# Causal attention: query groups of 256 instead of 384, two heads in one bank, the mask added in PSUM

## What was changed

A group has 256 queries (two tiles of 128), 17 groups for each image instead of 11. One bank now holds two heads, 2 x 256 columns, filled by two matmuls and read by one instruction of VectorE or ScalarE. On the diagonal a third kind of matmul adds -2^40 above the diagonal, in the same accumulation (identity times a triangle in bfloat16); VectorE's masked maximum and GpSimd's selection go. The last group of an image, which has one real token, takes 16 columns through scores, exponentials and values. Scores and maxima are sent in pairs, matmul by matmul. The rows of maxima have two buffers and two semaphores; the exponentials have four slots of four heads instead of three. The pacing has new constants.

```diff
-        negw = late([P, GW])
-        MXB = late([P, 2, UN, NG])
-        mB = late([P, UN])
-        mstr = late([P, 2, UN, 2], F16)
-        MT = late([2 * NH, GW], F16)
+        tri = late([P, 2, P])
+        tri16 = late([P, 2, P], BF16)
+        QW = 2 * P
+        NQ = -(-NT // 2)
+        UQ = 2 * NH
+        MXB = late([P, 2, UQ, NQ])
+        mB = late([P, UQ])
+        mstr = late([P, 2, UQ, 2], F16)
+        MT = late([2 * NH, 2, QW], F16)
         mw = late([P, 6])
         mrow = late([2, P])
-        PB = A0[:, 0:2 * UN * GW].bitcast(F32).rearrange("p (k n) -> p k n", k=UN)
-        masked = A2[:, 0:2 * UN * GW].bitcast(F32).rearrange("p (k n) -> p k n", k=UN)
-        obr = sb("obr", [P, TPG, NH])
+        SLOTS = 4
+        PB = A0[:, 0:2 * SLOTS * NH * QW].bitcast(F32).rearrange("p (s k n) -> p s k n", s=SLOTS, k=NH)
+        obr = sb("obr", [P, 2, NH])
...
-        order = [(0, g) for g in range(NG)] + [(1, g) for g in reversed(range(NG))]
-
-        before = [UN * sum(g + 1 for _, g in order[:i]) for i in range(GT + 1)]
-        UNITS = before[GT]
-        KT = UNITS // NH
-        group_of = [i for i in range(GT) for _ in range(before[i + 1] - before[i])]
+        b_mr = [sem("b_maximum_rows_%d" % k) for k in range(2)]
+
+        order = [(0, g) for g in range(NQ)] + [(1, g) for g in reversed(range(NQ))]
+        GB = len(order)
+
+        q_tiles = lambda g: min(2, NT - 2 * g)
+        q_cols = lambda g: QW if q_tiles(g) == 2 else 16
+        running = lambda counts: [sum(counts[:i]) for i in range(len(counts) + 1)]
+        e_before = running([2 * (2 * g + q_tiles(g)) for _, g in order])
+        m_before = running([2 * (g + 1) * q_tiles(g) for _, g in order])
+        EU, MU = e_before[GB], m_before[GB]
+        group_of_e = [i for i in range(GB) for _ in range(e_before[i + 1] - e_before[i])]
+        group_of_m = [i for i in range(GB) for _ in range(m_before[i + 1] - m_before[i])]
         def paced(exp_time, max_time, lead):
             at, t = [], 0.0
-            for n in range(UNITS):
-                t = max(t, max_time * before[group_of[n] + 1] + lead)
-                at.append(min(int(t / max_time) + 4, UNITS))
-                t += exp_time
+            for n in range(EU):
+                g = order[group_of_e[n]][1]
+                t = max(t, max_time * m_before[group_of_e[n] + 1] + lead)
+                at.append(min(int(t / max_time) + 3, MU))
+                t += exp_time * q_cols(g) / QW
             return at
-        ahead = paced(0.40, 0.47, 10.0)
-        turned_at = [min(before[m + 1] + 3, UNITS) for m in range(GT)]
-        exps_before_turn = [sum(a < turned_at[m] for a in ahead) for m in range(GT)]
-        FIN = 11
-        maxima_before_fin = [ahead[before[i + 1] + FIN] if i + 1 < GT else UNITS for i in range(GT)]
+        ahead = paced(0.50, 0.60, 12.0)
+        TURN, FIN, KEEP, PVL = 6, 7, 1, 4
+        turned_at = [min(m_before[m + 1] + TURN, MU) for m in range(GB)]
+        exps_before_turn = [sum(a < turned_at[m] for a in ahead) for m in range(GB)]
+        maxima_before_fin = [ahead[e_before[i + 1] + FIN] if e_before[i + 1] + FIN < EU else MU for i in range(GB)]
...
             for i, (b, g) in enumerate(order):
                 sp.wait_ge(b_mc, i + 1)
-                for p in range(2):
-                    for y in range(2):
-                        k = 2 * p + y
-                        sp.dma_start(QB[y * D + KP:y * D + KR, p, (b * NG + g) * GW:(b * NG + g + 1) * GW],
-                                     MT[2 * k:2 * k + 2, :]).then_inc(b_mr, 16)
+                q0 = b * NP + g * QW
+                w = q_tiles(g) * P
+                for y in range(2):
+                    for p in range(2):
+                        k = 2 * y + p
+                        sp.dma_start(QB[y * D + KP:y * D + KR, p, q0:q0 + w], MT[2 * k:2 * k + 2, i % 2, 0:w]).then_inc(b_mr[i % 2], 16)
...
-            def qk(n):
-                i = group_of[n]
+
+            def qk(n, p):
+                i = group_of_e[n]
                 b, g = order[i]
-                j, p, y = (n - before[i]) // NH, n // 2 % 2, n % 2
-                lo = max(j - g * TPG, 0) * P
-                if n >= 3:
+                j, y = (n - e_before[i]) // 2, n % 2
+                lo, hi = max(j - 2 * g, 0) * P, q_cols(g)
+                q0 = b * NP + g * QW
+                if p == 0 and n >= 3:
                     pe.wait_ge(b_ex, n - 2)
-                nc.tensor.matmul(PS[:, n % 3, lo:GW], KB[half(y, KR), b * NP + j * P:b * NP + (j + 1) * P],
-                                 QB[half(y, KR), p, (b * NG + g) * GW + lo:(b * NG + g + 1) * GW], start=True, stop=True).then_inc(b_s2, 1)
-
-            def mx(n):
-                m = group_of[n]
+                edge = j >= 2 * g
+                ins = nc.tensor.matmul(PS[:, n % 3, p * QW + lo:p * QW + hi], KB[half(y, KR), b * NP + j * P:b * NP + (j + 1) * P],
+                                       QB[half(y, KR), p, q0 + lo:q0 + hi], start=True, stop=not edge, skip_group_check=True)
+                if edge:
+                    w = min(hi - lo, P)
+                    ins = nc.tensor.matmul(PS[:, n % 3, p * QW + lo:p * QW + lo + w], ident16[:, :], tri16[:, 1, 0:w],
+                                           start=False, stop=True, skip_group_check=True)
+                if p == 1:
+                    ins.then_inc(b_s2, 1)
+
+            def mx(n, p):
+                m = group_of_m[n]
                 b, g = order[m]
-                jj, k = (n - before[m]) // UN, n % UN
-                a, p, y = k // NH, k // 2 % 2, k % 2
-                w = GW if jj < g else (a + 1) * P
-                at = ((b * NG + g) * TPG + a) * P
-                if n >= 3:
+                r = n - m_before[m]
+                kb, a, y = r // (2 * q_tiles(g)), r // 2 % q_tiles(g), n % 2
+                edge = kb == g
+                w = (a + 1) * P if edge else QW
+                at, k0 = b * NP + g * QW + a * P, b * NP + kb * QW
+                if p == 0 and n >= 3:
                     pe.wait_ge(b_s1f, n - 2)
-                nc.tensor.matmul(PS[:, 3 + n % 3, 0:w], QB[half(y, KP), p, at:at + P],
-                                 KB[half(y, KP), b * NP + jj * GW:b * NP + jj * GW + w], start=True, stop=True).then_inc(b_s1, 1)
+                ins = nc.tensor.matmul(PS[:, 3 + n % 3, p * QW:p * QW + w], QB[half(y, KP), p, at:at + P], KB[half(y, KP), k0:k0 + w],
+                                       start=True, stop=not edge, skip_group_check=True)
+                if edge:
+                    ins = nc.tensor.matmul(PS[:, 3 + n % 3, p * QW + a * P:p * QW + w], ident16[:, :], tri16[:, 0, :],
+                                           start=False, stop=True, skip_group_check=True)
+                if p == 1:
+                    ins.then_inc(b_s1, 1)
             def pv(t):
-                i = group_of[t * NH]
+                i = group_of_e[2 * t]
                 b, g = order[i]
-                j = t - before[i] // NH
-                u, lo = j % TPG, max(j - g * TPG, 0) * P
-                pe.wait_ge(b_ex, (t + 1) * NH)
-                if j >= g * TPG:
-                    pe.wait_ge(b_sel, i * UN + NH * (u + 1))
+                j = t - e_before[i] // 2
+                lo, hi = max(j - 2 * g, 0) * P, q_cols(g)
+                pe.wait_ge(b_ex, 2 * t + 2)
                 if j == 0 and i:
                     pe.wait_ge(b_ot, i)
                 for k in range(NH):
-                    h, y = 2 * (k % 2) + k // 2, k % 2
-                    ins = nc.tensor.matmul(PS[32 * h:32 * h + HD + 1, 6, lo:GW], VB[:, b * NT + j, y, :], PB[:, NH * u + k, lo:GW],
+                    ins = nc.tensor.matmul(PS[32 * k:32 * k + HD + 1, 6, lo:hi], VB[:, b * NT + j, k // 2, :], PB[:, t % SLOTS, k, lo:hi],
                                            start=(j == 0), stop=True, skip_group_check=True)
                 ins.then_inc(b_pv, 1)
+
+            shared = [(0, 0)]
...
-            diagonal = lambda t: t - before[group_of[t * NH]] // NH >= TPG * order[group_of[t * NH]][1]
+                    maxima_done(maxima_sent[0])
+
             next_pv = 0
-            for n in range(UNITS):
-                i = group_of[n]
-                maxima(ahead[n])
-                if n == before[i]:
-                    pe.wait_ge(b_mr, 64 * (i + 1))
-                qk(n)
-                if next_pv * NH + (9 if diagonal(next_pv) else 7) == n:
+            for n in range(EU):
+                i = group_of_e[n]
+                maxima(ahead[n] - 1)
+                if n == e_before[i]:
+                    pe.wait_ge(b_mr[i % 2], 64 * (i // 2 + 1))
+                paired = maxima_sent[0] < ahead[n]
+                for p in range(2):
+                    qk(n, p)
+                    if paired:
+                        mx(maxima_sent[0], p)
+                if paired:
+                    maxima_sent[0] += 1
+                    maxima_done(maxima_sent[0])
```

(217 more changed lines are left out.)

1 line of the change is left out of this document (removed).

## The computation

```python
q = (h @ wq.T).reshape(Bx, Tx, NH, HD).transpose(0, 2, 1, 3)      # NH = 4, HD = 16
k = (h @ wk.T).reshape(Bx, Tx, NKV, HD).transpose(0, 2, 1, 3)     # NKV = 2
v = (h @ wv.T).reshape(Bx, Tx, NKV, HD).transpose(0, 2, 1, 3)
q = q * cos + _rotate_half(q) * sin
k = k * cos + _rotate_half(k) * sin
k = jnp.repeat(k, NREP, axis=1)
v = jnp.repeat(v, NREP, axis=1)
scores = jnp.einsum('bhtd,bhsd->bhts', q, k) / jnp.sqrt(jnp.float32(HD))
causal = jnp.tril(jnp.ones((Tx, Tx), dtype=bool))
scores = jnp.where(causal[None, None], scores, jnp.float32(-1e+30))
att = jax.nn.softmax(scores, axis=-1)
y = jnp.einsum('bhts,bhsd->bhtd', att, v).transpose(0, 2, 1, 3).reshape(Bx, Tx, Cx)
x = x + y @ wo.T
```

## Where the time went without the edit

| | before |
|---|---|
| time, median of 3 (lowest to highest) | 3413.68 us (3410.17 to 3415.89) |
| the profiled execution: time, span | 3416.39 us, 3414.5 us |
| TensorE busy, share of the span | 2616.8 us, 77% |
| VectorE (DVE) busy | 2075.4 us, 61% |
| ScalarE (ACT) busy | 1481.5 us, 43% |
| GpSimd (POOL) busy | 569.1 us, 17% |
| mean granted TensorE clock | 0.815 |
| maxima of whole blocks (L809), first and last start | 1216.2 us, 2210.7 us |

### Profiler output for the unedited kernel

One profiled execution on the slowest core, in us unless ns is written; L12 is line 12 of the kernel. 1 busy time (PEld: TensorE's weight loads), 2 busy tenths in 40 slices (PEclk: granted clock), 3 DMA queues, 4 the chain that ended last, 5 costly groups with the idle time before them and its releaser, 6 DMA issues.

```text
span 3414.5 us, 53936 instructions
## 1 busy us (share of the span) xinstructions
PE 2616.8 (77%) x15908; PEld 1071.5 (31%) x15908; DVE 2075.4 (61%) x4295; ACT 1481.5 (43%) x3130; POOL 569.1 (17%) x867
## 2 busy tenths in 40 slices
PE   5379999999999488888888988884599996644160
PEld 1134444444443322222222222233244442322150
DVE  7755555555553777777877777616666667783014
ACT  3235454444445545565566667643233333212020
POOL 5201111111111000000000000038300000221526
PEclk9579999999999767888888889755699997665585
DMA  1100000000000000000000000000000000000213
GB/s 42 50 0 0 0 0 0 0 0 0 0 0 0 38 1 1 1 1 1 1 1 1 1 1 1 1 22 9 1 0 0 0 0 24 0 0 7 44 37 44
DMA packets 49139, 28.52 MB, mean 8 GB/s; under 512 B 43758, under 2 KB 45388, under 8 KB 48620
## 3 DMA queue, kind: packets, MB, share of 16 engines
q1 hardware_dynamic: 43996, 20.39, 2.4%
q0 software_dynamic: 5008, 6.40, 1.1%
HBM read 15.60 MB, written 12.13 MB: 8 GB/s over the span
## 4 chain that ended last, share of the span: by engine, by line
PE 65%; DVE 14%; issue 8%; POOL 6%; ACT 5%; DMA 1%; SPq 1%; DVEq 0%; POOLq 0%; ACTq 0%; PEldq 0%
PE PS L636 10%; PE PS L1910 8%; PE PS L1893 8%; PE PS L621 7%; PE PS L1901 7%; PE PS L609 5%; PE PS L1020 4%; PE PS L1025 3%; DVE A L809 3%; PE PS L1038 3%; ACT A L722 3%; POOL A L2059 2%; POOL XN L1645 2%; POOL expert_rows L1639 2%; PE PS L1795 1%
## 5 line engine op out<-in xcount | busy, mean ns | idle before, releaser
L722 ACT ACTIVATE A<-PS 128x384 f32<-128x384 f32 (+2 forms) x1584 | 630.4, 477 | 377.8 <-PE PS L609 376.4
L809 DVE TENSOR_REDUCE A<-PS 128x1 f32<-128x384 f32 x1320 | 648.4, 549 | 173.4 <-PE PS L621 167.9
L2210 DVE TENSOR_REDUCE A<-PS 128x384 f32 x726 | 393.0, 556 | 364.0 <-PE PS L1901 333.6
L2025 ACT ACTIVATE A<-PS,A 128x384 f32<-128x384 f32 x726 | 410.5, 581 | 353.7 <-PE PS L1893 336.1
L621 PE MATMUL PS<-A 48*128 48x384 f16 (+2 forms) x1584 | 455.7, 373 | 40.3 <-DVE A L809 28.4
L609 PE MATMUL PS<-A 50*128 50x384 f16 (+2 forms) x1584 | 427.4, 359 | 43.7 <-ACT A L722 41.0
L636 PE MATMUL PS<-A 128*17 128x384 f32 (+2 forms) x3168 | 375.4, 552 | 16.3 <-ACT OT L734 16.3
L1901 PE MATMUL PS<-A 128*128 (+1 forms) x1452 | 365.6, 338 | 9.1 <-DVE A L2210 6.5
L1893 PE MATMUL PS<-A 128*128 (+1 forms) x1452 | 364.1, 338 | 3.8 <-ACT A L2025 3.8
L1910 PE MATMUL PS<-A 128*64 128x384 f32 x1452 | 295.5, 503 | 0.0
L2066 POOL TENSOR_TENSOR A<-XN,valid 128x192 f32 (+1 forms) x242 | 122.2, 509 | 883.5 <-PE PS L1910 770.4
(11 more groups left out here) (367 smaller groups left out, 2752.5 us busy)
## 6 DMA issues: line engine op xcount, KB each, us to landing
expert_rows<-zeros POOLq DMA_DIRECT2D x1, 3072.0 KB, 10.6
A<-expert_rows SPq DMA_DIRECT2D x4, 768.0 KB, 9.3
expert_outputs<-A SPq DMA_DIRECT2D x8, 320.0 KB
tokens_scratch<-A SPq DMA_DIRECT2D x1, 2048.0 KB, 6.3
H<-tokens_scratch SPq DMA_DIRECT2D x2, 992.0 KB
A<-in_xpad SPq DMA_DIRECT2D x1, 1584.0 KB, 9.0
A<-A SPq DMA_DIRECT2D x88, 1.5 KB
A<-in_f_w SPq DMA_DIRECT2D x2, 704.0 KB, 5.1
```

Of the source, the lines that this page charges most:

```text
L722: nc.scalar.activation(PB[:, k, c:GW], PS[:, n % 3, c:GW], ACT.Exp, scale=1.0 / SS).then_inc(b_ex, 1)
L809: ins = nc.vector.tensor_reduce(MXB[:, m % 2, k, jj:jj + 1], PS[:, 3 + n % 3, 0:GW], AX.X, ALU.max)
L2025: nc.scalar.activation(PT[:, k, :], PS[:, k % 3, 0:GW], ACT.Exp, scale=msc[:, 3:4]).then_inc(a_ex, 1)
L2210: nc.vector.tensor_reduce(MX[:, u, bass.ds(jj, 1)], PS[:, 3 + u, 0:GW], AX.X, ALU.max).then_inc(a_s1f, 1)
```

## On the chip

Run time went up by 2.8%.

The kernel took 3509.16 us (median of 4, 3508.36 to 3512.22) against 3414.69 before: 1.0278 times as long, 95% interval 1.0266 to 1.0291, so 94 us slower. The profiled execution took 3508.36 us.

What follows compares the result with a forecast made beforehand. TensorE was taken to set the attention stage's pace: 820 to 840 us of work at a clock near 0.92 gives about 915 us instead of about 1000, 85 less of 3414 us. Forecast 3330 us, range 3225 to 3450.

Steps and rivals of the forecast that it cites:

- the price of the mask products: Attention stage, TensorE: about 540 mask products of 128 columns come in, score and value columns fall 5%, work taken as equal.
- both terms of that sum: Attention stage: TensorE's work, 820 to 840 us at full clock, and the granted clock near 0.92, together about 915 us.
- The clock: Attention stage: shorter bursts of lone maxima at changes of group raise TensorE's mean granted clock from 0.84 to near 0.92.
- The way to the other side: Changes of group: 34 clock drops instead of 22, about 10 us each, cost 120 us against 60 saved; 3475 us; slower 26%.
- VectorE's maxima: Attention stage, VectorE: wider instructions over 1156 maxima bring it from about 770 to 710 us.
- an exponential of 512 columns: Attention stage, ScalarE: each takes about 0.55 us; over 1220 of them ScalarE drops from 630 to 600 us.
- TensorE does set the pace: Attention stage: TensorE bounds it, busy 152.5 of 170 us at a granted clock of 0.84; VectorE 129 us, ScalarE 108.

## Review

### Why the prediction was wrong

**The main cause** of the 94 us lost is the mask made on TensorE: 528 products over all 128 rows of the array, set between scores and maxima that use one half of the rows each. Left out of the changed kernel, they took 207 us with them (3509 to 3302 us); put alone into the kernel before, they cost 155 us (3412 to 3567). Kept in place but cut to 64 rows, in the half of the array where their score is made, they cost 4 us (3306). Moved to free columns of the same bank, so that they add to nothing, they cost nearly as much as ever (3558 against 3567). So it is neither their columns nor their adding, but the change from halves to the whole array and back. The Trainium skill, TensorEngine Tiling (Array Packing), section Key Properties, says that changing the tiling mode, not just the tile, drains TensorE. The trace agrees: the weights of a mask product loaded only after a gap of 0.16 us, and the next score started 0.16 us behind it.

**The step that failed** is the price of the mask products. The prediction, 3330 us, set "about 540 mask products of 128 columns" against 5% fewer columns elsewhere, took TensorE's work as equal, 820 to 840 us at full clock, and divided it by a clock of 0.92. Counting columns was the fault. At a granted clock of 1.00, with the score and the maximum in the same half, a score, a maximum and a mask product took 0.43 us, and 0.23 us with mask products of 64 rows. One stretch with 8 mask products of the maxima took 5.94 us, and 3.87 with products of 64 rows: 0.26 us more for each (2.07/8).

The products struck both terms of that sum. The length of the stage times its granted clock was about 830 us with them (1158 at 0.72) and about 750 without (950 at 0.79). By this arithmetic, which is no measurement, about half of their 207 us came as work and half by the lower clock. That 830 lies in the forecast of 820 to 840 is luck. About 1000 us at 0.84 give the 840 with TensorE's idle time counted as work, a tenth of the stage before; the rest of the change took most of that idle time away, and the mask products put their own cost in its place.

**The clock** failed as a step too. The prediction let shorter bursts of lone maxima raise it from 0.84 to 0.92 in the stage; over the whole stage it fell from 0.81 to 0.72, and no run came near 0.92. Stretches at about 0.50 grew from 384 to 612 us. Without the mask products they were 368, so 34 changes of group left nearly as much as 22, and the clock of 0.79 was no higher than before; with the mask products in the old grouping they were 574. Much of what the products add stands at the end of the stage, where groups are small: there the clock was 0.57 with them and 0.94 without. Why a stage with these products stays longer at 1.2 GHz was not tried apart; products that keep TensorE at work during lone maxima raised the clock to 0.80 and gave no time back (3522 us).

**The way to the other side** that the prediction named, 34 changes of group at 10 us of loss each for 3475 us, came near the time by another road. With 34 changes and no mask products, the kernel was 110 us faster than before, and its time at the lower clock was no longer than with 22.

**What held.** VectorE's maxima went from 771 us (648.4 plain and 122.4 masked, accumulator reads with them) to 722.3, forecast 710; an exponential of 512 columns came every 0.553 us (566.1/1024), forecast 0.55. TensorE does set the pace: it was busy 98% of the stage. Without its mask products, and so with no mask at all, the changed kernel was faster than before by 110 us; with products of 64 rows, which leave out half of each triangle, its stage took 958 us where that of the kernel before took 1062. What the wider instructions gain with the whole mask in place, no run shows.

**Not foreseen at all:** two heads in one bank also means two matmuls in the same half of the array. Ordering the maxima so that 777 instead of 462 of the 875 that go with a score use the other half brought 85 us (3424.5 us). That is a second cost, and it doesn't replace the first: with the mask products still in, that kernel was not yet faster than before. The smaller groups also bring more sets of value products, 610 instead of 396 (4880/8 and 3168/8 records). These use all 128 rows too, in every kernel here, and where they follow scores and maxima at a clock of 1.00, their weight loads wait 0.21 us. What that costs was not tried.

### What to carry to other kernels

A matmul is not priced by its columns alone: between matmuls that use half of the array's rows, one that uses all of them costs the overlap of both neighbours as well. A mask folded into PSUM should keep the row half of the product that it is added to, or stand where all products use the whole array. The first was tried here with half of the mask alone (3306 us); the whole mask that way, in two products for each block, and the second were not tried. And where two halves can work side by side, the order in which matmuls are issued is part of the design: alternate the halves matmul by matmul.

### What the runs showed of the hardware

- Two matmuls over 50 and 48 rows, in opposite halves of the array, start together: a score and a maximum of 256 columns each took 0.11 to 0.12 us as a pair at 2.4 GHz. This pairing is worth 85 us in this stage where 315 more pairs get it.
- A product of 128 columns over 128 rows between them cost 0.26 us more than one over 64 rows in a stretch at a granted clock of 1.00, and 0.39 us on the mean of the whole stage, the lower clock included (207/528).
- The same product over 64 rows, in the half where its score is made, cost next to nothing: 4 us for all 528.
- That a product adds to words written by the matmul just ahead of it cost some 12 us at most in 528 cases.
- The granted clock of the last 172 us of the stage was 0.57 with these products, with TensorE shown as busy for 99% of them, and 0.94 in the last 164 us without, at 95%. What makes the difference was not tried apart.
- TensorE shown as busy for 98% of a stage was not at its peak: at a clock of 1.00, 36 matmuls started in 4 us on the diagonal and 57 elsewhere.
